# Last two output units: attention added to x early on GpSimd, the two final sums moved to VectorE

### What is the reference?

```python
xn = layernorm(x)                                  # x: (1, 16384, 4096) f32
q = einsum('bse,edh->bsdh', xn, Wq) + bq           # D = 128, 32 heads
k = einsum('bse,edh->bsdh', xn, Wk) + bk           # 8 heads, repeated 4 times
v = einsum('bse,edh->bsdh', xn, Wv) + bv
scores = einsum('bsdh,bseh->bsde', q, k) / sqrt(D) # per token, d against e
attn = einsum('bsde,bseh->bsdh', softmax(scores), v).reshape(x.shape)
W = (nibbles of qweight) * scales + zeros          # 4096 x 4096
ffn = einsum('bsi,oi->bso', xn, W) + 2 * (xn @ lora_A.T) @ lora_B.T
x = x + attn + ffn
```

### What does the change do?

For units 126 and 127 GpSimd only adds attention to x (`add_og_x`), in slots `DENSE - 31` and `DENSE - 25`, that is behind its work for unit 125. The load of unit 126's attention into `ogl` is issued in slot `DENSE - 58`, ahead of that of unit 125. Behind its loop VectorE adds, for each of the two units, x with attention to `tt` (`add_ogx`), and then the low-rank bank and `tt` into `xr` (`finish_unit`), instead of `add_low`; the stores wait for these sums. GpSimd adds nothing for the two units after their low-rank products. Three semaphores are new.

```diff
--- before.py
+++ after.py
@@ -186,6 +186,10 @@
     _add.append(_a)
     FIX_LOAD[_load[-1]] = _u
     FIX_ADD[_add[-1]] = _u
+
+
+FINAL = (NU - 2, NU - 1)
+OGX_AT = {DENSE - 31: NU - 2, DENSE - 25: NU - 1}
 ADDS = []
 for _u in range(NU):
     ADDS.append((ADDS[-1] if ADDS else 0) + (2 if direct(_u) else 1))
@@ -361,6 +365,9 @@
         s_t2 = sem("t2")
         s_xr = [sem("xr0"), sem("xr1"), sem("xr2")]
         s_add = sem("add")
+        s_ogx = sem("ogx")
+        s_tz = sem("tz")
+        s_fin = sem("fin")
         s_y = [sem("y0"), sem("y1"), sem("y2")]
         s_sel = sem("sel")
         s_kl = [sem("kl0"), sem("kl1")]
@@ -556,8 +563,11 @@
                     m = OUT_OF[s - 6]
                     e.wait_ge(s_og, 5 * (m + 1))
                     e.dma_start(out=ogd[m * 128:(m + 1) * 128, :], in_=og).then_inc(s_ogs, 16)
-                for u in LOW_AT.get(s + 12, ()):
+                early = (NU - 2,) if s == DENSE - 58 else ()
+                for u in early + tuple(LOW_AT.get(s + 12, ())):
                     if not direct(u) or u % MT == MT - 1:
+                        continue
+                    if u in FINAL and u not in early:
                         continue
                     nb, m = divmod(u, MT)
                     i = DIRECT.index(u)
@@ -568,7 +578,10 @@
                                 in_=ogd[m * 128:(m + 1) * 128, nb * 128:(nb + 1) * 128]
                                 ).then_inc(s_ogl[i % 2], 16)
                 for u in LOW_AT.get(s - 13, ()):
-                    e.wait_ge(s_add, ADDS[u])
+                    if u in FINAL:
+                        e.wait_ge(s_fin, u - FINAL[0] + 1)
+                    else:
+                        e.wait_ge(s_add, ADDS[u])
                     e.dma_start(out=out_rows(u), in_=xr[:, u % 3, :]).then_inc(s_y[u % 3], 16)
                 if s in FIX_LOAD:
                     u = FIX_LOAD[s]
@@ -1163,7 +1176,8 @@
                 for u in SCALE_AT.get(s, ()):
                     scale(u)
                 for u in LOW_AT.get(s - 2, ()):
-                    add_low(u)
+                    if u not in FINAL:
+                        add_low(u)
                 for what, n, *part in STEP_AT.get(s, ()):
                     if what == "split":
                         split(n, *part)
@@ -1171,6 +1185,23 @@
                         attn_recip(n)
                     else:
                         attn_out(n, *part)
+
+            def add_ogx(u):
+
+                e.wait_ge(s_t1, u + 1)
+                e.wait_ge(s_ogx, u - FINAL[0] + 1)
+                e.tensor_tensor(tt[:, u % 2, :], tt[:, u % 2, :], xr[:, u % 3, :],
+                                ALU.add).then_inc(s_tz, 1)
+
+            def finish_unit(u):
+                e.wait_ge(s_l2, u + 1)
+                e.wait_ge(s_tz, u - FINAL[0] + 1)
+                e.tensor_tensor(xr[:, u % 3, :], pd[u % 3][:, :], tt[:, u % 2, :],
+                                ALU.add).then_inc(s_fin, 1)
+
+            for u in FINAL:
+                add_ogx(u)
+                finish_unit(u)
 
 
         def act_prog(e):
@@ -1418,6 +1449,20 @@
                 e.tensor_tensor(xr[:, u % 3, :], xr[:, u % 3, :], tt[:, u % 2, :],
                                 ALU.add).then_inc(s_add, 1)
 
+            def add_og_x(u):
+                nb, m = divmod(u, MT)
+                e.wait_ge(s_xr[u % 3], 16 * nth(u, 3))
+                if m == MT - 1:
+                    e.wait_ge(s_og, 5 * MT)
+                    a = og[:, nb * 128:(nb + 1) * 128]
+                else:
+                    i = DIRECT.index(u)
+                    e.wait_ge(s_ogl[i % 2], 16 * (i // 2 + 1))
+                    a = ogl[:, i % 2, :]
+                y = xr[:, u % 3, :].rearrange("p (c j) -> p c j", j=4)
+                e.tensor_tensor(y, y, a.unsqueeze(2).broadcast_to([128, 128, 4]),
+                                ALU.add).then_inc(s_ogx, 1)
+
             def add_og(u):
                 nb, m = divmod(u, MT)
                 i = FIXUP.index(u)
@@ -1444,7 +1489,10 @@
                 if g is not None:
                     diagonal(g, qbd, qst, s_B, 2 * g)
                 for u in LOW_AT.get(s - 7, ()):
-                    add_x(u)
+                    if u not in FINAL:
+                        add_x(u)
+                if s in OGX_AT:
+                    add_og_x(OGX_AT[s])
                 if s in FIX_ADD:
                     add_og(FIX_ADD[s])
                 if s in LAST_AT:
```

### Where does the old version spend its time?

How to read it: one execution, slowest core, us unless ns; L and a number is a source line. 1 busy time by engine, 2 the same in 40 slices (tenths; PEclk the granted TensorE clock), 3 DMA queues, 4 the chain that set the end, 5 groups by cost and what they waited for, 6 DMA issues and landing times.

```text
span 1942.5 us, 39177 instructions; the slowest of 8 cores (1933.9 to 1942.5 us)
## 1 busy us (share of the span) xinstructions
PE 1867.5 (96%) x13654; PEld 846.2 (44%) x13728; DVE 963.5 (50%) x1399; ACT 440.6 (23%) x515; POOL 683.4 (35%) x665
## 2 busy tenths in 40 slices
PE   3898999999999999999999999999999999999997
PEld 2444444444444444444444444444444444444443
DVE  5675322332424023222567667667567666666642
ACT  3353200000001100001333333333333333333320
POOL 3233200000000000001445445655665665665654
PEclk9998999999999999999999999999999999999999
DMA  8754686849898424311355545646456565665653
GB/s 241 220 178 162 143 204 192 220 139 235 272 280 279 154 93 150 60 31 51 95 128 126 139 106 134 156 127 146 123 144 145 156 157 134 172 157 132 184 163 125
DMA packets 198848, 303.55 MB, mean 156 GB/s; under 512 B 76930, under 2 KB 116226, under 8 KB 187394
## 3 DMA queue, kind: packets, MB, share of 16 engines
q1 hardware_dynamic: 146064, 242.46, 40.7%
q0 software_dynamic: 12176, 32.79, 11.9%
q10 hardware_dynamic: 40418, 25.79, 4.5%
HBM read 251.68 MB, written 88.35 MB: 175 GB/s over the span
## 4 chain that ended last, share of the span: by engine, by line
PE 88%; DMA 5%; DVE 3%; issue 2%; SPq 1%; POOL 1%; ACT 0%; POOLq 0%; DVEq 0%; another core or an unknown queue 0%; ACTq 0%
PE pd L794 39%; PE ps L736 22%; PE ps L758 11%; PE ps L819 4%; PE pa L866 3%; PE ps L675 3%; DMA out<-xrl 3%; PE ps L846 2%; SPq L455 1%; DMA xuf<-xin 1%; PE ps L830 1%; POOL xns L1315 1%; DVE mx L1109 1%; DMA ring<-wk 1%; DVE stats L897 1%
## 5 line engine op out<-in xcount | busy, mean ns | idle before, releaser
L794 PE MATMUL pd<-ffw,xnT 128*128 128x512 fp8e4 x3584 | 838.0, 379 | 0.4 <-DVE tt L1134 0.4
L794 PEld LDWEIGHTS pd<-ffw,xnT 128*128 128x128 bf16 x3584 | 317.0, 97 | 332.8 <-issue 3.7
L1109 DVE TENSOR_REDUCE mx<-ps 128x8 bf16<-128x1024 f32 x256 | 313.5, 1224 | 291.6 <-PE ps L819 291.3
L736 PE MATMUL ps<-ring,xnT 128*128 128x512 bf16 x2007 | 440.5, 379 | 5.0 <-DMA ring<-wk 1.8
L1241 ACT ACTIVATE et<-ps 128x1024 bf16<-128x1024 f32 x256 | 261.9, 1023 | 647.1 <-PE ps L846 647.0
L736 PEld LDWEIGHTS ps<-ring,xnT 128*128 128x128 bf16 x2048 | 200.2, 98 | 245.0 <-issue 3.8
L1397 POOL TENSOR_TENSOR qbd<-qst,mask 128x512 bf16<-128x512 bf16 x128 | 133.2, 1040 | 287.2 <-PE ps L846 284.2
L758 PE MATMUL ps<-xnT,ring 128*128 128x512 bf16 x1004 | 220.1, 379 | 1.1
L926 DVE TENSOR_TENSOR stg<-ps,bias 128x512 bf16<-128x512 f32 x64 | 44.3, 692 | 308.8 <-PE ps L736 308.8
L1418 POOL TENSOR_TENSOR xr<-xr,tt 128x512 f32<-128x512 f32 x112 | 156.1, 1395 | 56.1 <-DVE tt L1134 45.5
L1397 POOL TENSOR_TENSOR kbd<-kst,mask 128x512 bf16<-128x512 bf16 x128 | 135.3, 1057 | 85.0 <-PE ps L819 76.6
(11 more groups left out here) (78 smaller groups left out, 1276.9 us busy)
## 6 DMA issues: line engine op xcount, KB each, us to landing
wraw<-wq SPq DMA_DIRECT2D x64, 1024.0 KB, 6.9
xr<-xin SPq DMA_DIRECT2D x112, 256.0 KB, 3.4
out<-xr SPq DMA_DIRECT2D x112, 256.0 KB, 2.3
xt<-xin SPq DMA_DIRECT2D x48, 512.0 KB, 9.8
fy<-out SPq DMA_DIRECT2D x70, 256.0 KB, 4.7
out<-fy SPq DMA_DIRECT2D x70, 256.0 KB, 3.8
od<-avs ACTq DMA_DIRECT2D x512, 18.0 KB
ods<-od SPq DMA_DIRECT2D x16, 576.0 KB, 5.4
```

Of the source, the lines that this page charges most:

```text
L736: ins = e.matmul(ps[:, mm * 512:(mm + 1) * 512], xnT[:, k, m * 128:(m + 1) * 128], ring[:, (oo + 4) % 6 * 8 + kk, :], start=(k == 0), stop ...
L794: ins = e.matmul(pd[u % 3][:, :], xnT[:, k, m * 128:(m + 1) * 128], ffw[:, hb % 3, c % 4, q * 512:(q + 1) * 512].bitcast(FP8), start=(c == ...
L1109: e.reduce_max(dst, ps[:, hh * 1024:(hh + 1) * 1024].rearrange("p (j i e) -> p j i e", j=2, i=4), axis=AX.X).then_inc(s_mx, 1)
```

### What were the times without the change?

| what | value |
|---|---|
| time, median of 3 | 1943.11 us (1942.99 to 1943.51) |
| profiled execution, slowest core (core 6), span | 1942.5 us |
| spans of the 8 cores | 1933.9 to 1942.5 us |
| granted TensorE clock, die 0 / die 1 | 0.990 / 0.991 |
| busy: TensorE / VectorE / ScalarE / GpSimd | 96% / 50% / 23% / 35% |
| TensorE busy in the last of 40 slices (1894 to 1942.5 us) | 7 tenths |
| mean DMA rate | 156 GB/s |

### Faster or slower?

About level: a run takes 0.48% less time than it did.

| | before | after |
|---|---|---|
| time, executions free of disturbance | 1943.05 us (median) | 1933.19 and 1935.36 us |
| ratio, 95% interval | | 0.9952 (0.9931 to 0.9974) |
| profiled execution, span of the slowest core | 1942.5 us (core 6) | 1931.6 us (core 5) |
| spans of the 8 cores | 1933.9 to 1942.5 us | 1923.1 to 1931.6 us |
| start of unit 127's scaling on that core | 1929.04 us | 1925.52 us |

What follows compares the result with a forecast made beforehand. TensorE sets the pace until near 1929 us, then a 13 us serial tail ends with GpSimd's drain. About 1.6 us from additions and 5.6 from the drain make 7.2 less, span end 1935.3; expected 1935.9 us, between 1934.0 and 1938.3.

Steps and rivals of the forecast that it cites:

- The step from the additions to VectorE: Tail behind unit 127's scaling: VectorE's four additions of about 0.75 us end near 1932.65, 1.6 us before GpSimd did.
- From the last sum to the landing of the store: End of the tail: VectorE's additions end near 1932.65, the store issues at 1932.75 and lands 2.3 us later at 1935.05.
- The step that the drain takes 8.0 us wherever it stands behind GpSimd's last addition: GpSimd's closing drain: additions end near 1923.5, GpSimd is through at 1931.5, and 5.6 us are hidden behind matmuls.
- The prediction's own counter-case: Closing drain cannot finish before other engines: only the additions' 1.6 us remain, time 1941.5, no change (chance 0.10).
- the sum's silence on everything ahead of the tail: Before unit 127's scaling: the change acts only in the 13 us tail, and the scaling start of 1929.04 was kept.

### Why the tail was right and the total was not

**The cause of the gain.** Behind GpSimd's last instruction the kernel before spent 8.0 us in GpSimd's closing drain, and this, not the last store, ended the program: the store had landed at 1936.6, the drain ended at 1942.2 and the span at 1942.5. The changed kernel gives GpSimd nothing to do behind the last matmuls, so the drain is over at 1927.65 while the span ends at 1931.6. With an early GpSimd drain added to the kernel before and nothing else changed, the time from VectorE's last scaling to the end (the tail, here the median of the eight cores) fell from 13.4 to 7.9 us and the kernel took 0.9963 (0.9948 to 0.9977) of its time. With a GpSimd instruction of 0.10 us added behind the changed kernel's last sum, that stretch rose again from 6.1 to 11.9 us. So of the 7.3 us of the tail, 5.5 are the drain (13.4 to 7.9) and 1.8 the shorter chain of sums (7.9 to 6.1; the last sum ends 3.5 us after the scaling and not 5.3).

**The step from the additions to VectorE was right.** The prediction put four additions of about 0.75 us in place of two and had them end 3.6 us after the start of unit 127's scaling; they ended 3.5 us after it. From the last sum to the landing of the store it allowed 2.4 us, and that took 2.4 (1928.99 to 1931.4); the end followed within 0.3 us. The whole tail was forecast at 6.3 us and took 6.1.

**The step that the drain takes 8.0 us wherever it stands behind GpSimd's last addition was right for this change, and its doubt was settled.** The prediction's own counter-case was that the drain belongs to the program's end and can't finish before the other engines; in the changed kernel it finished at 1927.65, ahead of VectorE's last sum. But "8 us behind the last addition" is not the general form: with an early drain, which ended 8.0 us behind the work ahead of it, the closing one took 0.17 us. The 8 us fell due once, at the first drain behind the kernel's work, while the drain in the barrier at the very start took 41 ns. What GpSimd works off in them stays open: no run changed what it had issued before, and behind the early drains came only a memset or four additions, so no run shows what would make the 8 us due again. The Trainium skill, in "VectorE: DVE Perf Modes", section "The DRAIN you can't avoid", tells of drains in a program's preamble and postamble of about 12 ns on all five engines. The closing drains of SyncE (7 ns) and ScalarE (8 ns) here are like that, and GpSimd's of 9294 ns is not; these drains are the kernel's own barrier's, and the measurement decides.

**The step that failed is the sum's silence on everything ahead of the tail.** The forecast was 7.2 us less, 1935.9, with a lower bound of 1934.0; the measured ratio makes it 9.3 us less, 1933.7. The two executions behind it, 1933.19 and 1935.36 us, lie on both sides of that bound. The prediction carried the start of unit 127's scaling over from the profile before as if it were fixed, and left only 1.9 us below for it. In the profiled executions it came 3.5 us earlier on the slowest core: the projections were 2.1 us shorter (1.8 of them one late weight load on the old slowest core) and the dense loop 1.7, while the stretch before them was 0.3 longer. That first stretch alone ran from 219.3 to 229.2 us between the cores of one execution. The metric is the slowest of eight cores that end up to 10 us apart, so its value moves with which core is unlucky. The kernel before was itself less steady than its first four executions (1942.89 to 1943.51 us) made it look: in two later sets its executions free of disturbance ran from 1942.87 to 1949.05 us and from 1944.28 to 1952.79 us. Nothing shows that part of the gain to be the change's doing, and two kernels with the same tail of 6.1 us speak against it: with only VectorE's sums moved the time was 0.9967 (0.9953 to 0.9981) of before, and with the whole change, an early drain and a small GpSimd instruction at the end 0.9965 (0.9952 to 0.9979), where 7.4 us of tail are worth 0.9962. The forecast's 0.9963 lies inside the interval of the changed kernel's own ratio (0.9931 to 0.9974), so the 2.2 us beyond the forecast may be chance. The dense loop's 1.3 us in the median may in part be the change's: three unused semaphores in the kernel before brought its median from 1033.4 to 1032.5 us. But the changed kernel with an early drain, which has these semaphores too, took 1033.5 us there, and the three alone showed nothing in the total (1.0005, 0.9974 to 1.0037), so the cause of the earlier start stays open.

**Which half of the change did it.** The prediction took the change as one. With the early attention additions alone the tail was 12.4 to 12.5 us and the kernel 0.9994 (0.9982 to 1.0005) of before; with VectorE's final sums alone the tail was 6.0 to 6.3 us. The early slots matter only in that GpSimd's last instruction must lie some 8 us ahead of the last store's landing, and it very nearly did so even from its old place: on one core of eight its drain ended 0.3 us behind the landing.

### What carries over to other kernels?

Look at the closing drains of every engine as well as at the last store: if one ends last, the time lies behind that engine's last instruction, whatever that instruction is. Either let that engine finish early or give it an explicit drain while others still work; here one such instruction was worth 5.5 us of the tail and moving the work 7.3. And when a forecast for the slowest of several cores is a few microseconds, take the spread of the stages ahead over the cores into its range, even if the four executions of the kernel before that you have agree to 0.6 us.

### What did the runs show of the hardware?

- GpSimd's first drain behind the kernel's work took 8.0 us from the end of its last instruction, whether that was a 1.26 us addition (1934.23 to 1942.2) or a memset of 0.10 us (1935.2 to 1943.2), and it could run while the other engines worked (1919.64 to 1927.65, with VectorE's last scaling at 1925.52). A second drain took 0.17 us behind a memset, and in another kernel it ended 0.1 us behind the addition that was running.
- Two VectorE additions of 128x512 f32 follow each other in 0.61 us where the second doesn't wait for the first, and in 0.79 us where it does. In the pairs shown the waiting addition is also the one that reads PSUM, so that the wait alone makes the difference is not shown. The Trainium skill, in "VectorE: DVE Perf Modes", section "The DRAIN you can't avoid", tells of stale values measured where a VectorE instruction read what the one in front of it had just written and no semaphore stood between them. No run here left the wait out.
